# Image 1's input and its embedding in quarters, three constants ahead of it, the rest behind, and one order table for another, in a two-layer vision tower on eight cores

## The chip, the cores and the metric

The kernel runs as one program on the 8 NeuronCores of one Trainium2 chip, two dies of four cores each. Each core works on its own two images and talks to no other. A core has five engines with a queue each: PE (TensorE, matrix products), DVE (VectorE), ACT (ScalarE), POOL (GpSimd) and SP (SyncE, which here only issues DMA transfers). Each runs its instructions strictly in the order of its queue and waits on semaphores. The metric is the device time of the slowest core, in microseconds (us); smaller is better. 534.71 us is the median of three runs before the change (531.94 to 563.5).

## What is computed

A batch of 16 images, two for each core. The whole chain is

```
h = tok(x, W)                                   # patches along T, rfft, @ W.T: 1024 tokens of 64 channels
h = h + attn0(layernorm(h))                     # 8 heads of 8, causal, softmax, projection
h = h + moe(layernorm(h))                       # 16 experts, top 2, a layernorm inside
h = h + attn1(layernorm(h))                     # 4 heads of 16, not causal
h = h + slice_attention(layernorm(h))           # 8 heads, 64 slices
```

What the change touches most closely is the first line and the start of the second:

```
xp = jnp.pad(x, ((0, 0), (0, 0), (0, PAD), (0, 0)), mode='edge')
patches = xp[:, :, idx, :]                      # PATCH_LEN = 16, STRIDE = 8: 16 patches
xf = jnp.fft.rfft(patches, axis=-2, norm='ortho')
x_emb = jnp.concatenate([x_real, x_imag], axis=-1) @ W.T
...
qkv = x @ w_qkv + b_qkv
att = jnp.where(causal[None, None], q @ k.T / sqrt(HD), -inf);  att = softmax(att);  y = att @ v
```

## The kernel before

The phases are `tok` (embedding), `attn0`, `moe`, `attn1` and `slice`. Each has functions `sync`, `tensor`, `scalar`, `vector` and `gpsimd`, which hold a `step(what, b, arg)` for one engine; `b` is the image, 0 or 1. What sets the order is a list written out in `tower_order()` (L1656): every engine goes through this one list and issues what its own `step` has for each entry. So the list sets the order of each queue, and nothing else does.

**Embedding.** `sync` loads the weights `w18` and `dft` (370 KB), then image 0 in four pieces of 4 patches (640 KB and three of 512 KB), then `ii` (L226, L228). PE folds the Fourier matrix into W (L247), then multiplies each piece in fp32 (L261): for a piece of 4 patches 8 products of 256 columns, for a piece of 8 patches 8 of 512. The trace shows each fp32 product as two MATMUL records. ACT copies each piece to `tok_ab` (L289), where one buffer serves both images. "join" (L276) multiplies with `ii` and gives the tokens, which DVE copies to `h` (L305). `PIECES = (4, 2)`: image 1 comes in two halves (1152 and 1024 KB), each embedded in one step ("halves", 0 and 1), and its transfers stand behind the eleven constants of `attn0` in SP's queue.

**Start of attn0.** For image 0, each half of the tokens (`arg` 0, 1) goes through a layer norm in five DVE operations (L59, L61, L63, L65, L67), one root on POOL (L73) and one scaling on DVE (L123, "scale"). Then PE turns it (L718, "xt"), ACT copies, PE makes queries and keys (L725, "qk"), ACT adds the bias twice (L603 fp32, L604 bf16), and the fp32 values are split in three bf16 parts (L541, L542, L544): half 0 on DVE, half 1 on POOL. PE multiplies the values ("v", L748). "expand" (L742) spreads half 0's parts into the layout of the scores, by PE, ACT and DVE. From its start on the attention runs: "max0" and the list `FOUND0` say how many row maxima (PE product L662, DVE reduction L814; one is called a granule) are found ahead and in each of the 48 steps of attention; a step ("do" and "and") makes 4 score tiles on PE (L700), 4 exponentials on ACT (L584) and the products of the step before (L686).

**Image 1.** Its queries and keys go by way of DRAM: parts on POOL, three stores from SP and three from POOL (`stack`, L519), then loads ("fetch", L457, L458). Its first granules stand in step 13; steps 11 and 12 have none. `NCONST` is the semaphore count that the turn (PE), the bias (ACT) and the output bias (DVE) wait for: all nine plain constants.

## Time and profile before

| | us |
|---|---|
| median of 3 runs | 534.71 |
| the profiled execution | 534.25 |
| its span on the slowest core (core 4) | 532.5 |
| spans of cores 0 to 7 | 528.9, 527.1, 529.9, 525.9, 532.5, 531.7, 529.8, 527.0 |
| start of expand's first product (L742), cores 0 to 7 | 34.3, 32.8, 34.8, 33.5, 37.1, 37.1, 36.5, 34.5 |
| PE, DVE, ACT, POOL busy on core 4 | 454.2, 358.3, 278.7, 150.0 |

The span is the time from a core's first to its last instruction; the run's time is 1.75 us more than the longest span. "Busy" of an engine is the sum of its instructions without waits. In a row of the timeline stand start, duration, engine, line, operation, destination<-source, shape and count, and in brackets how long the engine had been idle and who released it. A transfer's row gives its size and the time from issue to landing.

### The profile page before, as it was taken

The page shows a single profiled execution, that of the slowest core. Times are in us where ns is not written, and L with a number is a line of the kernel's source. Part 1 is how long each engine was busy: PE and PEld are TensorE (multiplying, and loading weights), DVE is VectorE, ACT ScalarE, POOL GpSimd, SP SyncE. Part 2 cuts the span into 40 slices and gives each one's busy share as a digit, 9 for nine tenths or more (in the row PEclk, how much of TensorE's full clock was granted, in tenths as well). Part 3 has the DMA queues.
Part 4 walks back from the last instruction along what each step waited for, and adds up shares of the span by engine and source line. Part 5 has one row for each costly group of instructions (what it writes and reads, how often), then busy time and mean ns, then how long its engine had stood idle before and what let it go on. Part 6 is the DMA issues. An engine that isn't in the chain of part 4 may idle for free.

```text
span 532.5 us, 8041 instructions; the slowest of 8 cores (525.9 to 532.5 us)
## 1 busy us (share of the span) xinstructions
PE 454.2 (85%) x2882; PEld 188.5 (35%) x2882; DVE 358.3 (67%) x773; ACT 278.7 (52%) x569; POOL 150.0 (28%) x159
## 2 busy tenths in 40 slices
...
GB/s 228 211 4 117 172 2 2 61 133 81 3 1 2 1 3 1 0 1 1 1 86 71 84 1 1 121 1 0 159 23 3 1 2 1 0 0 2 2 20 21
DMA packets 17994, 21.65 MB, mean 41 GB/s; under 512 B 7363, under 2 KB 15211, under 8 KB 17570
## 3 DMA queue, kind: packets, MB, share of 16 engines
...
## 4 chain that ended last, share of the span: by engine, by line
PE 50%; DVE 23%; ACT 8%; DMA 7%; issue 5%; SPq 4%; POOL 2%; ACTq 0%; DVEq 0%; POOLq 0%
DVE attn_mxp L814 11%; PE banks L686 9%; PE banks L700 8%; PE banks L662 8%; PE banks L1106 5%; PE banks L1055 4%; DMA attn_ks<-attn_stack 3%; ACT attn_probs L584 3%; DMA tok_x<-tok_x_dram 2%; PE banks L261 2%; DMA attn_stack<-attn_parts 2%; DVE sl_ls L1644 2%; DVE sl_mx L1642 2%; SPq L519 1%; PE banks L1527 1%
## 5 line engine op out<-in xcount | busy, mean ns | idle before, releaser
L584 ACT ACTIVATE attn_probs<-banks 128x512 f32<-128x512 f32 (+3 forms) x320 | 150.8, 538 | 108.9 <-PE banks L700 59.3
L814 DVE TENSOR_REDUCE attn_mxp<-banks 128x1 f32<-128x512 f32 (+3 forms) x320 | 176.7, 603 | 26.4 <-PE banks L662 15.5
L662 PE MATMUL banks<-attn_ks,attn_qs 99*128 99x512 bf16 (+4 forms) x320 | 109.5, 371 | 19.0 <-DVE attn_mxp L814 13.1
L700 PE MATMUL banks<-attn_qs,attn_ks 99*128 99x512 bf16 (+4 forms) x320 | 98.4, 356 | 9.2 <-ACT attn_probs L584 7.1
L686 PE MATMUL banks<-attn_probs,attn_v 128*32 128x512 f32 (+3 forms) x640 | 76.7, 552 | 0.8 <-ACT attn_probs L584 0.6
L662 PEld LDWEIGHTS banks<-attn_ks,attn_qs 128*128 128x128 bf16 (+1 forms) x320 | 30.6, 99 | 92.7 <-DVE attn_mxp L814 72.6
L1035 ACT ACTIVATE moe_hs<-banks,moe_b 128x512 f32<-128x512 f32 x64 | 43.8, 688 | 36.1 <-PE banks L1106 35.6
L988 POOL TENSOR_TENSOR moe_yt<-moe_yt,moe_yw 128x512 f32<-128x512 f32 x28 | 35.9, 1281 | 94.6 <-DVE moe_yw L1156 93.8
L73 POOL TENSOR_TENSOR norm_stat<-norm_stat,norm_mhalf 128x4 f32<-128x4 f32 x16 | 16.4, 1032 | 143.0 <-DVE norm_stat L67 142.9
L1106 PE MATMUL banks<-norm_xt,moe_w1p 128*128 128x512 bf16 x192 | 53.3, 388 | 1.5 <-ACT attn_ot L575 0.8
L700 PEld LDWEIGHTS banks<-attn_qs,attn_ks 128*128 128x128 bf16 (+1 forms) x320 | 30.0, 99 | 69.3 <-ACT attn_probs L584 55.1
L1055 PE MATMUL banks<-moe_hs,moe_w 128*64 128x512 f32 x128 | 35.5, 633 | 3.1 <-DVE moe_yt L1152 3.1
L1106 PEld LDWEIGHTS banks<-norm_xt,moe_w1p 128*128 128x128 bf16 x192 | 16.5, 99 | 37.7 <-ACT moe_hs L1035 16.6
L665 PE MATMUL banks<-attn_mask,identb 128*128 128x128 bf16 x128 | 28.9, 234 | 0.0
L1318 POOL TENSOR_TENSOR sl_wn<-sl_es,sl_rs 128x512 f32<-128x512 f32 x16 | 16.9, 1058 | 34.0 <-DVE sl_rs L1579 34.0
L703 PE MATMUL banks<-attn_mask,identb 128*128 128x128 bf16 x128 | 26.2, 219 | 0.0
L1156 DVE TENSOR_TENSOR moe_yw<-banks,moe_ws 128x512 f32<-128x512 f32 x28 | 18.9, 685 | 10.1 <-PE banks L1055 10.0
L1044 ACT ACTIVATE moe_ws<-banks 128x512 f32<-128x512 f32 x32 | 19.0, 593 | 10.1 <-PE banks L1116 5.7
L261 PE MATMUL banks<-tok_x,tok_mw 128*64 128x256 f32 (+1 forms) x96 | 18.0, 539 | 5.3 <-DMA tok_x<-tok_x_dram 5.3
L1410 ACT ACTIVATE sl_es<-sl_ls 128x512 f32<-128x512 f32 x16 | 10.1, 630 | 20.3 <-DVE sl_ls L1644 18.6
L686 PEld LDWEIGHTS banks<-attn_probs,attn_v 128*32 128x32 f32 x640 | 12.7, 108 | 19.5 <-ACT attn_probs L584 10.3
L1642 DVE TENSOR_REDUCE sl_mx<-banks 128x8 f32<-128x512 f32 x16 | 10.9, 681 | 11.8 <-PE banks L1551 11.8
(211 smaller groups left out, 584.5 us busy)
## 6 DMA issues: line engine op xcount, KB each, us to landing
...
tok_x<-tok_x_dram SPq DMA_DIRECT2D x1, 1152.0 KB, 11.3
...
```

The lines of the kernel that those rows point to most:

```text
L261: r = pe.matmul(banks[64 * k:64 * k + 64, PIECE_BANKS[b][n], 0:64 * size], mw[:, k, j, :], xs[b][:, size * n + k:size * n + k + size, j, : ...
L584: act_e.activation(probs[:, GH * slot + j, 0:w], scores_t[:, n % SCORES, 0:w], ACT.Exp, scale=SCALE).then_inc(exp_done, 1)
L662: r = pe.matmul(out[:, 0:w], qs[b][0:K, qt // QT, hh // PACK, P * (qt % QT):P * (qt % QT) + P], ks[b][0:K, kh, hh, 0:w], start=True, stop= ...
L665: r = pe.matmul(out[:, w - P:w], identb[:], mask[:, 0, :], start=False, stop=True)
L686: r = pe.matmul(out_t[32 * j:32 * j + 32, q0 - 512 * qh:512], vv[b][:, kt, h0 + j, :], probs[:, GH * slot + j, 0:w], start=(kt == 0), stop ...
L700: r = pe.matmul(into, ks[b][0:K, kt // 4, h0 + j, P * (kt % 4):P * (kt % 4) + P], qs[b][0:K, qh, (h0 + j) // PACK, q0 - 512 * qh:512], sta ...
L703: r = pe.matmul(into[:, 0:P], identb[:], mask[:, 1, :], start=False, stop=True)
L814: dve.tensor_reduce(mxp[:, k % 4, j, qt % QT, kh:kh + 1], banks[:, plan.bank[n], 0:w], AX.X, ALU.max)\
L988: pool.tensor_tensor(yt[:, half, :], yt[:, half, :], yw[:, p % 2, :], ALU.add).then_inc(pair_added, 1)
L1035: a.activation(hs[:, s % 4, :], zb[:, s % 2, :], ACT.Relu, bias=b1[:, s % E:s % E + 1])\
L1055: r = pe.matmul(yb[64 * k:64 * k + 64, p % 2, :], w2[:, 2 * p % E + k, :], hs[:, (2 * p + k) % 4, :], start=True, stop=True, skip_group_ch ...
L1106: r = pe.matmul(zb[:, s % 2, :], w1p[w][:, e, :], x[b][:, 4 * half:4 * half + 4, :].rearrange("p t q -> p (t q)"), start=(k == 0), stop=(k ...
```

## The change

1. SP's queue. Behind image 0's input and `ii` come only `ident`, `wqk` and `bqk` (192.5 KB, counted by `s_const`), then image 1's input in four transfers, then the other eight constants of `attn0` (672.5 KB: `pickq` and `ones3` counted by `s_pick` as before, the six others by the new semaphore `s_later`).
2. Who waits: the turn and the bias on ACT wait for `s_const`, which is now three constants (two in attn1); "v" of image 0, the first "max0" and the output bias wait for `s_later`.
3. Image 1 is embedded in four steps of 4 patches ("quarter", 0 to 3) in PSUM banks 0, 1, 0, 1. Quarter 2 waits until ACT has copied quarter 0. The unused `keep_warm` and its wait go.
4. `tower_order`, `FOUND0` and `FOUND1` are new tables. The number of row maxima is the same.

```diff
-                for n in range(PIECES[b]):
-                    size = 16 // PIECES[b]
-                    rows = slice(size * n + 1 if n else 0, size * n + size + 1)
+                for n in range(4):
+                    rows = slice(4 * n + 1 if n else 0, 4 * n + 5)
                     sp.dma_start(xs[b][:, rows], io["x"][b][:, rows]).then_inc(x_loaded[b][n], 16)
...
-            elif what == "halves":
-                nh = arg
+            elif what == "quarter":
+                n = arg
                 if b:
-                    pe.wait_ge(ab_kept, through(b - 1, nh))
...
+                    pe.wait_ge(ab_kept, n + 1 if n < 2 else n + 3)
+                pe.wait_ge(x_loaded[b][n], 16)
...
+    loads = [(wqk, "wqk"), (bqk, "bqk")]
+    later = [(wv, "wv"), (bv, "bv"), (wp, "wp"), (bp, "bp")]
     if item == 0:
-        loads += [(ident, "ident"), (identb, "identb"), (mask, "mask")]
-    NCONST = 16 * len(loads)
+        loads = [(ident, "ident")] + loads
+        later = later[0:2] + [(identb, "identb"), (mask, "mask")] + later[2:]
+    NCONST, NLATER = 16 * len(loads), 16 * len(later)
...
             elif what == "v":
+                if b == 0:
+                    pe.wait_ge(s_later, NLATER)
...
     put("tok", 1, "load")
-    put("tok", 0, ("halves", 0), ("halves", 1), "join")
-    put("tok", 1, ("halves", 0))
...
+    put("attn0", 0, "later")
+    put("tok", 0, ("quarter", 0), ("quarter", 1), ("quarter", 2), ("quarter", 3), "join")
+    put("tok", 1, ("quarter", 0), ("quarter", 1), ("quarter", 2))
...
-FOUND0 = (14, 8, 6, 8, 2, 5, 4, 2, 6, 9, 4, 0, 0, 8, 0, 5, 5, 8, 5, 5, 1, 7, 3, 3, 7, 5, 1, 6, 2, 6, 3, 0, 4,
-          4, 5, 0, 3, 0, 0, 0, 0, 0, 0, 0, 0, 0, 0, 0)
+FOUND0 = (16, 7, 2, 6, 6, 6, 4, 2, 6, 9, 4, 0, 0, 13, 1, 0, 8, 3, 5, 6, 1, 5, 4, 3, 8, 5, 1, 8, 0, 5, 5, 1, 4,
+          2, 5, 0, 3, 0, 0, 0, 0, 0, 0, 0, 0, 0, 0, 0)
```

The first place is the start of PE's queue, from the embedding of image 0 (`tok_x0`) to "expand" (L742 before, L723 after). Before the change:

```order
L261 MATMUL banks<-tok_x0,tok_mw 64x256 x32
L276 MATMUL banks<-tok_ii,tok_ab 128x64 x8
L261 MATMUL banks<-tok_x1,tok_mw 64x512 x8
L718 MATMUL banks<-ident,attn_xn 128x128 x4
L725 MATMUL banks<-attn_xt,attn0_wqk 128x256 x4
L261 MATMUL banks<-tok_x1,tok_mw 64x512 x8
L748 MATMUL banks<-attn0_wv,attn_xt 128x128 x4
L742 MATMUL banks<-attn_parts,attn0_pickq 128x512 x12
```

The same place of PE's queue with the change:

```order
L239 MATMUL banks<-tok_x0,tok_mw 64x256 x32
L253 MATMUL banks<-tok_ii,tok_ab 128x64 x8
L239 MATMUL banks<-tok_x1,tok_mw 64x256 x24
L699 MATMUL banks<-ident,attn_xn 128x128 x4
L706 MATMUL banks<-attn_xt,attn0_wqk 128x256 x2
L239 MATMUL banks<-tok_x1,tok_mw 64x256 x8
L706 MATMUL banks<-attn_xt,attn0_wqk 128x256 x2
L731 MATMUL banks<-attn0_wv,attn_xt 128x128 x4
L723 MATMUL banks<-attn_parts,attn0_pickq 128x512 x12
```

Three quarters of image 1 now stand ahead of the turn, where half of it stood, and the last quarter stands between the two query-key products.

The second place is DVE's queue in the layer norm of image 0 (`attn_xn` is written by "scale"). Before the change the two halves of the tokens alternate:

```order
L59 TENSOR_REDUCE norm_stat<-h 128x4 x2
L61 SCALAR_TENSOR_TENSOR norm_xc<-norm_stat,h 128x256 x2
L63 TENSOR_TENSOR norm_xsq<-norm_xc 128x256 x2
L65 TENSOR_REDUCE norm_stat<-norm_xsq 128x4 x2
L67 TENSOR_SCALAR norm_stat<-norm_stat 128x4 x2
L123 SCALAR_TENSOR_TENSOR attn_xn<-norm_xc,norm_stat 128x256 x2
```

The same place of DVE's queue with the change:

```order
L59 TENSOR_REDUCE norm_stat<-h 128x4
L61 SCALAR_TENSOR_TENSOR norm_xc<-norm_stat,h 128x256
L63 TENSOR_TENSOR norm_xsq<-norm_xc 128x256
L59 TENSOR_REDUCE norm_stat<-h 128x4
L65 TENSOR_REDUCE norm_stat<-norm_xsq 128x4
L67 TENSOR_SCALAR norm_stat<-norm_stat 128x4
L123 SCALAR_TENSOR_TENSOR attn_xn<-norm_xc,norm_stat 128x256
L61 SCALAR_TENSOR_TENSOR norm_xc<-norm_stat,h 128x256
L63 TENSOR_TENSOR norm_xsq<-norm_xc 128x256
L65 TENSOR_REDUCE norm_stat<-norm_xsq 128x4
L67 TENSOR_SCALAR norm_stat<-norm_stat 128x4
L123 SCALAR_TENSOR_TENSOR attn_xn<-norm_xc,norm_stat 128x256
```

Half 0 is now scaled before the last four operations of half 1 begin.

The third place is PE's queue where image 1's turn (L718 before, L699 after) and its first query-key product (L725 before, L706 after) stand, in steps 7 and 8 of image 0's attention. Before the change:

```order
L718 MATMUL banks<-ident,attn_xn 128x128 x2
L686 MATMUL banks<-attn_probs,attn_v0 32x128 x4
L662 MATMUL banks<-attn_ks0,attn_qs0 128x128
L665 MATMUL banks<-attn_mask,identb 128x128
L662 MATMUL banks<-attn_ks0,attn_qs0 128x128
L665 MATMUL banks<-attn_mask,identb 128x128
L700 MATMUL banks<-attn_qs0,attn_ks0 128x512
L662 MATMUL banks<-attn_ks0,attn_qs0 128x128
L665 MATMUL banks<-attn_mask,identb 128x128
L725 MATMUL banks<-attn_xt,attn0_wqk 128x256 x2
```

The same place with the change:

```order
L699 MATMUL banks<-ident,attn_xn 128x128 x2
L681 MATMUL banks<-attn_qs0,attn_ks0 128x512 x2
L643 MATMUL banks<-attn_ks0,attn_qs0 128x512 x2
L681 MATMUL banks<-attn_qs0,attn_ks0 128x512
L643 MATMUL banks<-attn_ks0,attn_qs0 128x512
L706 MATMUL banks<-attn_xt,attn0_wqk 128x256 x2
L667 MATMUL banks<-attn_probs,attn_v0 32x128 x4
```

The product stood behind the step's last row maxima and now stands ahead of the products that open its second part.

## Rows read from the trace of the kernel before

**Rows 1.** L742 on two cores: durations ns min/median/max, first to last start (us).
```profile
core 1 of [0, 1, 2, 3, 4, 5, 6, 7], span 527.1 us
L742 PE MATMUL banks<-attn_parts,attn_pickq x24: 372/376/631, 32.8 to 48.5; 64*128 64x512 bf16 x24
...
core 4 of [0, 1, 2, 3, 4, 5, 6, 7], span 532.5 us
L742 PE MATMUL banks<-attn_parts,attn_pickq x24: 372/376/627, 37.1 to 52.9; 64*128 64x512 bf16 x24
```

**Rows 2.** Transfers of core 4, issued 1.2 to 13.4 us: size, us to landing.
```profile
tok_x<-tok_x_dram SPq DMA_DIRECT2D x1, 640.0 KB, 8.4
...
tok_x<-tok_x_dram SPq DMA_DIRECT2D x1, 1152.0 KB, 11.3
tok_x<-tok_x_dram SPq DMA_DIRECT2D x1, 1024.0 KB, 13.2
...
attn_pickq<-attn_pickq_dram SPq DMA_DIRECT2D x1, 384.0 KB, 3.8
...
attn_ones<-attn_ones_dram SPq DMA_DIRECT2D x1, 0.5 KB, 7.5
```

**Rows 3.** SP's timeline on core 4, issues alone (columns as above).
```profile
11.14 0.43 SPq L475 DMA_DIRECT2D attn_pickq<-attn_pickq_dram  x1
11.61 0.67 SPq L476 DMA_DIRECT2D attn_ones<-attn_ones_dram  x1
12.32 1.11 SPq L226 DMA_DIRECT2D tok_x<-tok_x_dram  x2
```

**Rows 4.** The timeline of core 4, 17 to 38 us, all engines.
```profile
17.43 0.60 ACT L289 ACTIVATE tok_ab<-banks 128x256 f32<-128x256 f32 x1 [1.13 <-PE banks L261]
...
19.90 1.97 PE L276 MATMUL banks<-tok_ii,tok_ab 128*128 128x64 f32 x16 [0.79 <-ACT tok_ab L289]
...
22.25 0.74 DVE L59 TENSOR_REDUCE norm_stat<-h 128x4 f32<-128x256 f32 x2
...
23.77 5.35 PE L261 MATMUL banks<-tok_x,tok_mw 128*64 128x512 f32 x16 [1.90 <-DMA tok_x<-tok_x_dram]
...
25.14 2.01 POOL L73 TENSOR_TENSOR norm_stat<-norm_stat,norm_mhalf 128x4 f32<-128x4 f32 x2 [12.82 <-DVE norm_stat L67]
...
27.19 0.43 DVE L123 SCALAR_TENSOR_TENSOR attn_xn<-norm_xc,norm_stat 128x256 f32<-128x256 f32 x1 [0.56 <-POOL norm_stat L73]
...
29.05 0.66 PE L718 MATMUL banks<-ident,attn_xn 128*128 128x128 f32 x4
...
30.52 1.99 PE L725 MATMUL banks<-attn_xt,attn_wqk 128*128 128x256 f32 x8 [0.81 <-ACT attn_xt L591]
32.33 0.68 ACT L604 ACTIVATE attn_parts<-banks,attn_bqk 128x512 bf16<-128x512 f32 x1
...
32.44 3.65 PE L261 MATMUL banks<-tok_x,tok_mw 128*64 128x512 f32 x16
...
33.65 0.68 DVE L542 TENSOR_TENSOR attn_rest<-attn_qk,attn_parts 128x512 f32<-128x512 f32 x1
34.24 1.16 POOL L541 TENSOR_TENSOR attn_parts<-attn_qk,attn_parts 128x512 bf16<-128x512 f32 x1 [7.09 <-ACT attn_parts L604]
34.44 1.51 DVE L544 TENSOR_TENSOR attn_parts<-attn_rest,attn_parts 128x512 bf16<-128x512 f32 x1
...
36.02 1.16 PE L748 MATMUL banks<-attn_wv,attn_xt 128*128 128x128 f32 x8
```

**Rows 5.** Core 4 by stretch: length, busy us (instructions) by engine, clock, DMA.
```profile
24.00:28.00 4.00, 4.00 (x12) 1.36 (x10) 2.04 (x7) 0.00 (x0) 2.01 (x2) 0.57 0.03 13
...
104.20:112.20 8.00, 6.38 (x44) 3.04 (x42) 1.33 (x8) 5.65 (x11) 3.55 (x4) 1.00 0.51 122
113.00:144.80 31.80, 30.59 (x250) 13.32 (x249) 27.19 (x63) 18.52 (x46) 19.91 (x26) 1.00 0.30 66
```

**Rows 6.** PE's timeline on core 4 at image 1's first keys.
```profile
112.86 0.22 PE L662 MATMUL banks<-attn_ks,attn_qs 128*128 128x128 bf16 x1 [0.51 <-DMA attn_ks<-attn_stack]
```

452 lines of the change are left out of this document (224 added, 228 removed).

## The prediction

> **What bounds the kernel now.** I read the spans of all cores first, then PE's timeline from the start, then the chain that ended last. Two things are to be seen.
>
> First, the start decides a core's time. Core 1 begins "expand" (the first product that needs image 0's split queries) at 32.8 us and spans 527.1 us; core 4 begins it at 37.1 and spans 532.5 [rows 1]. From there to the end core 1 takes 527.1 - 32.8 = 494.3 us and core 4 532.5 - 37.1 = 495.4. With the table of starts above, all eight cores lie between 492.4 and 495.4: who starts 4 us late ends about 4 us late, and the slowest core is the one that counts.
>
> Second, why core 4 is late. PE ends the join at 19.90 + 1.97 = 21.87 and then idles 1.90 us for image 1's input; the first half takes 5.35 us, the second only 3.65 for the same 16 records [rows 4]. The turn of image 0, whose input was scaled early, starts only at 29.05. On core 4 image 1's two transfers are issued from 12.32 [rows 3] and land 11.3 and 13.2 us after their issue, near 23.6 and 26 us [rows 2]. After 24 us PE's granted clock is 0.57 of full on average, so mostly the lower level, 1.2 GHz, behind that idle stretch [rows 5].
>
> Later the chain of waits passes through image 1's keys: in 104.2 to 112.2 DVE is busy 1.33 of 8.00 us and PE 6.38 [rows 5], and PE waits 0.51 us for the keys' transfer [rows 6].
>
> **The change, part by part, on core 4.**
>
> *Input order.* Image 1 moves ahead of 672.5 KB of constants. Its first quarter ends after 370 + 2176 + 32 + 192.5 + 640 = about 3410 KB of the queue, where `pickq` ended before (3442 KB). `pickq` landed 3.8 us after 11.14, so at 14.9; `ones3`, next to it, at 11.61 + 7.5 = 19.1 [rows 2, 3]. I take the late one. The last quarter has 672.5 KB less ahead of it. Between landings near 10.0 (1010 KB: 1.61 + 8.4) and 26.1 (5618 KB) the queue moved about 286 KB per us, so it comes 2.35 us earlier, near 23.8, and quarter 2 near 22. PE asks for quarters 0, 1, 2, 3 at 21.9, 23.6, 25.3 and about 30: no wait is left. The deferred constants end where image 1 ended, near 26; "v" is reached at 33, so that new wait costs nothing. Were it late, expand and the first maxima would stand behind it.
>
> The Trainium skill, "DMA: Bandwidth & Descriptors", section "Queues, rings and completion order", says that each DMA engine takes descriptors in ring order but that a semaphore is complete only with the slowest engine. The spread between 14.9 and 19.1 agrees.
>
> *Quarters on PE.* A quarter costs what an image 0 piece costs: ACT's copy of one comes 0.60 + 1.13 = 1.73 us after the last [rows 4]. Three end at 21.87 + 5.2 = 27.1. Before, one half ended at 29.12. The work is the same: 4 x 1.73 = 6.9 against 2 x 3.65 = 7.3 at full clock. ACT has two copies more of 0.60 against 1.04; they lie beside PE.
>
> *Layer norm on DVE.* Two interleaved operations took 0.65 to 0.67; one that waits for the one before starts about 0.44 after it (duration near 0.41). Half 0: from 22.25 five operations and half 1's first between, to 24.45, root 1.0 on POOL [rows 4], scale at 25.6 instead of 26.2. Half 1: DVE waits out that root, then four operations from 25.9 to 27.5, root, scale from 28.6 to 29.0. Before it started at 27.19 [rows 4]. So half 1 is 1.4 us later, and now it is what comes late: turn of half 0 at 27.1 (was 29.05), of half 1 at 29.1 (was about 29.4).
>
> *To expand.* Query-key product of half 0 (half of 1.99) 29.5 to 30.5; quarter 3 to 32.2; second product to 33.1; "v" 1.16 to 34.3; ACT's two of 0.69 and 0.68 behind the second product end at 34.5, and expand needs them (bank 4). Half 0's parts on DVE: 31.9 + 0.69 + 0.68 + 0.68 = 34.0, if the last is not slowed. Before, it took 1.51 where its like took 0.68, while POOL worked from 34.24 [rows 4]; now POOL starts its parts at 34.5, after it. The Trainium skill, "GPSIMD Engine Reference", section "Specifications", says that VectorE and GpSimd share SBUF interfaces where DVE reads two SBUF operands; by it the last operation takes 0.68, against the row 1.51. At 1.51 the parts end at 34.8 and expand starts 0.4 later.
>
> Expand starts at 34.5 instead of 37.1: **-2.6 us** on core 4. On core 1 the same sum, counted from its join at 18.2, gives 32.8: no gain. The start gain thus falls to the slow cores only, and core 4 at 529.9 stays the slowest by a little: core 0, which began expand at 34.3 already, spans 528.9 (table above).
>
> *Image 1's keys.* The product stands 3 or 4 maxima and one group of products earlier. It starts a serial line over POOL, DRAM and back, so the keys come some 2 us sooner against the steps around them. At least the wait of 0.51 goes [rows 6]; at most all PE idle in 104.2 to 112.2, 8.00 - 6.38 = 1.62 [rows 5]. Nearer the first, since ACT and the row copies fill the rest: **-0.8 us**. Behind it PE is busy 30.59 of 31.80 us [rows 5], so step 13's 13 granules in place of 8 find little slack: 0 to +2.5 (5 x 0.70 less the 1 us in which DVE idled); I take 0, as later steps have as many fewer.
>
> *The other tables.* The same instructions from 120 us on in a slightly other order; POOL's order is almost the same. Nothing removes an instruction. I take 0 with bounds of -3 and +2.
>
> *Sum.* The profiled run took 534.25 (span 532.5 plus 1.75). 534.25 - 2.6 - 0.8 = 530.85; I say **530.8**. The median 534.7 is 0.5 above that run, so this is -0.7%.
>
> **Rivals.**
>
> *A. The idle moves and the clock falls later.* PE now idles from about 27.4 to 29.1, nearly the 1.90 us ahead of the low stretch of before. If the clock is at 1.2 GHz through one stretch like that at 24, quarter 3 takes 5.35 - 3.65 = 1.7 us more: 532.5. Against it: PE works without a break from 10.1 to 27.4 now. The Trainium skill, "TensorE: Matmul & The Clock Gate", says the clock starts low and falls back after idling; the low stretch in the row agrees, and the rule speaks against leaving any such hole. 0.2.
>
> *B. The same, all the way: slower.* If the low clock lasts from quarter 3 to "v", the 1.73 + 1.0 + 1.16 us of PE work double, +3.9, and expand starts at 38.4, 1.3 us after today's, with the maxima behind it also late. With the step-13 price of 2.5: 534.25 + 1.3 + 2.5 = 538; without, 535.5, so above 534.25 as soon as the low stretch exceeds the gap plus quarter 3 and the first product. Against it: DVE, not PE, sets the first 40 us of maxima. 0.12.
>
> *C. Nothing moves.* The last copy on ACT or input that still lands late (quarter 2 after 27) eats the start's gain: 533.5 to 535. For it: landings on the eight cores differ by 3 us. 0.13.
>
> *D. More is gained.* The new order also closes waits in moe or attn1, up to the bound of 3 us, and the key line gives 1.6: 526 to 528. 0.15.
>
> **How the numbers follow.** Forecast 0.4 (529 to 532). Range: leaving out the far end of B and of D, 526.5 to 535.5. Within 2% means 524.0 to 545.4, about what a measurement of this kernel can tell from no change. Only something beyond D is faster than that: 0.05; slower 0.03; same 0.92.
>
> **What would show it.** Right: no wait of PE for `tok_x` after 12 us; three quarters ending 7.2 us after the join starts, at a granted clock of 1.00; half 1's scale near 28.6; expand at 34.0 to 35 on cores 2, 4, 5, 6 and unchanged on 1, 3, 7; POOL's parts after DVE's; no wait for `attn_ks` near 110; from expand to the end 492 to 495 us. Wrong: a clock of 0.5 between 29 and 34; expand later than 36 on any core; a rest that differs from 494 by more than 3 us.

## The result, and the profile after

The changed kernel is slower by a little, where the prediction had it 0.7% faster. Ratio to the kernel before **1.0063 [1.0036, 1.0090]**; median 541.83 us (535.3 to 550.96, 11 executions) beside 535.34 us (531.94 to 563.5). In some executions of every kernel here cores of one die show a lower granted clock, as cores 4 and 5 (0.91) do in the profiled execution of the kernel after; ratios and mean spans leave such executions out, medians don't, and traces are read on the other, undisturbed cores. Of 534.71 us the ratio makes 538.1 us, above the range of 526.5 to 535.5.

The spans of three cores of the kernel after; then the first product of expand on two of them, in the columns of [rows 1]:

```profile
core 2: 529.1 us, clock 0.968
core 3: 533.0 us, clock 0.961
...
core 7: 528.3 us, clock 0.968
```
```profile
core 2 of [0, 1, 2, 3, 4, 5, 6, 7], span 529.1 us
...
L723 PE MATMUL banks<-attn_parts,attn_pickq x24: 372/484/631, 32.2 to 48.6; 64*128 64x512 bf16 x24
...
core 3 of [0, 1, 2, 3, 4, 5, 6, 7], span 533.0 us
...
L723 PE MATMUL banks<-attn_parts,attn_pickq x24: 372/376/631, 34.3 to 50.1; 64*128 64x512 bf16 x24
```

Core 3 begins expand at 34.3 us and needs 533.0 - 34.3 = 498.7 us more (the six undisturbed cores 494.6 to 499.1); before, all cores needed 492.4 to 495.4 behind that point [rows 1]. So the way to expand got shorter on the slow cores and the rest took more than that back. The start, on core 2 of the kernel after, timeline of 14 to 36 us, all engines (answers to [rows 4]):

```profile
17.24 1.97 PE L253 MATMUL banks<-tok_ii,tok_ab 128*128 128x64 f32 x16 [0.79 <-ACT tok_ab L265]
...
19.14 5.40 PE L239 MATMUL banks<-tok_x,tok_mw 128*64 128x256 f32 x48
...
25.92 0.42 DVE L123 SCALAR_TENSOR_TENSOR attn_xn<-norm_xc,norm_stat 128x256 f32<-128x256 f32 x1 [1.12 <-POOL norm_stat L73]
...
27.70 1.95 PE L239 MATMUL banks<-tok_x,tok_mw 128*64 128x256 f32 x16
...
30.56 0.69 DVE L525 TENSOR_TENSOR attn_parts<-attn_rest,attn_parts 128x512 bf16<-128x512 f32 x1
...
32.15 1.16 POOL L522 TENSOR_TENSOR attn_parts<-attn_qk,attn_parts 128x512 bf16<-128x512 f32 x1 [6.26 <-ACT attn_parts L585]
32.22 1.45 PE L723 MATMUL banks<-attn_parts,attn_pickq 64*128 64x512 bf16 x9 [0.62 <-ACT attn_parts L585]
```

PE goes from the join into three quarters with no idle time; quarter 3 takes 1.95 us; expand begins 32.22 - 17.24 = 14.98 us after the join's start. It is 15.0 on every undisturbed core, where before it was 14.6 to 17.6: a gain of 2.1 to 2.7 us on four cores, a loss of up to 0.4 on the others, 1.1 us in the mean. Now core 3 by stretch, in the columns of [rows 5], the first an answer to its first row; the fourth runs from the start of step 24 into step 26, the fifth is step 27:

```profile
24.00:28.00 4.00, 2.99 (x28) 1.64 (x23) 1.77 (x5) 1.42 (x3) 1.98 (x2) 1.00 0.00 2
29.00:34.00 5.00, 4.68 (x32) 3.19 (x31) 2.27 (x4) 3.38 (x6) 0.00 (x0) 1.00 0.00 0
109.90:115.90 6.00, 4.17 (x27) 1.54 (x26) 2.06 (x7) 1.86 (x5) 5.46 (x8) 0.74 0.72 148
144.90:153.50 8.60, 7.80 (x75) 4.35 (x76) 6.48 (x18) 5.61 (x14) 0.00 (x0) 1.00 0.00 0
154.90:159.30 4.40, 3.71 (x29) 1.91 (x28) 4.33 (x8) 1.02 (x6) 0.00 (x0) 1.00 0.00 0
```

The clock is 1.00 up to expand (before 0.57 in 24 to 28). The trouble comes later: in 109.9 to 115.9 PE is busy only 4.17 of 6.00 us, at a granted clock of 0.74. PE's timeline there (the answer to [rows 6]) and at step 24:

```profile
111.95 0.22 PE L643 MATMUL banks<-attn_ks,attn_qs 128*128 128x128 bf16 x1 [1.83 <-DMA attn_ks<-attn_stack]
...
148.35 0.66 PE L774 MATMUL banks<-ident,attn_ot 128*128 128x128 f32 x4 [0.76 <-ACT attn_ot L556]
```

The wait for image 1's keys, 0.51 us on core 4 before and meant to go, is 1.83 us. It is 1.2 to 2.1 us on five of the six undisturbed cores and 0.3 on core 6. Behind it core 3 alone falls to the lower clock; core 1, whose wait was 1.3 us, does steps 13 to 24 in 1.8 us less. Core 3 by stretch:

```profile
112.80:116.20 3.40, 3.40 (x19) 1.23 (x18) 1.51 (x5) 0.39 (x1) 3.19 (x4) 0.51 0.68 148
```

To see where the rest went I cut each core's trace at the start of ScalarE's first exponential (L565) of a step; steps 0 to 23 of attn0 are image 0's, 24 to 47 image 1's. Length of each stretch in us, least to most over the undisturbed cores:

| stretch | before | after | change |
|---|---|---|---|
| join to expand | 14.6 to 17.6 | 15.0 | +0.4 to -2.7 |
| expand to step 0 | 21.5 to 21.9 | 21.7 to 22.8 | 0 to +0.9 |
| steps 0 to 13 | 53.3 to 53.5 | 54.4 to 55.0 | +1.0 to +1.6 |
| steps 13 to 24 | 32.6 | 31.7 to 34.6 | -0.9 to +2.0 |
| steps 24 to 36 | 35.0 | 37.4 | +2.4 |
| steps 36 to 47 | 26.9 | 27.4 | +0.5 |
| step 47 to attn1's step 48 | 141.8 to 142.8 | 139.5 to 142.1 | about -2 |
| attn1's steps 48 to 60 | 45.4 to 47.3 | 45.4 to 49.8 | +1.3 in the mean |
| attn1's steps 60 to 72 | 39.9 | 38.4 to 39.0 | -0.9 to -1.5 |

The loss is in attn0, a gain of some 2 us lies behind it. The stretches from step 24 on belong to what the prediction called the other tables. Steps 24 to 36, the largest loss, on core 7, before and after:

```profile
142.10:177.20 35.10, 33.55 (x287) 16.44 (x285) 31.01 (x75) 24.44 (x61) 5.92 (x8) 1.00 0.01 2
142.80:180.20 37.40, 34.07 (x284) 16.38 (x283) 31.32 (x76) 24.87 (x60) 5.89 (x8) 1.00 0.01 1
```

PE was busy 96% of this stage before. Of the added 2.3 us 1.8 are idle time of PE, at full clock.

### The profile page after: what moved, and what is told of

Read it like the earlier page. It is cut to its first block, busy times and chain, and to the rows that moved or that the text cites. A ratio compares the mean times of both kernels' runs of the same rounds, so it can differ in the third digit from the quotient of the medians.

```text
span 544.0 us, 8114 instructions; the slowest of 8 cores (528.3 to 544.0 us)
## 1 busy us (share of the span) xinstructions
PE 471.8 (87%) x2914; PEld 198.2 (36%) x2914; DVE 354.6 (65%) x773; ACT 280.2 (51%) x571; POOL 149.8 (28%) x159
## 4 chain that ended last, share of the span: by engine, by line
PE 59%; DVE 19%; ACT 6%; DMA 6%; issue 4%; POOL 2%; SPq 2%; ACTq 0%; DVEq 0%; POOLq 0%
PE banks L667 11%; PE banks L643 10%; PE banks L681 10%; DVE attn_mxp L799 8%; PE banks L1091 5%; PE banks L1040 4%; DMA attn_ks<-attn_stack 2%; ACT attn_probs L565 2%; PE banks L239 2%; PE banks L706 2%; PE banks L1512 2%; DMA tok_x<-tok_x_dram 1%; PE banks L646 1%; DVE sl_mx L1627 1%; DVE sl_ls L1629 1%
## 5 line engine op out<-in xcount | busy, mean ns | idle before, releaser
L565 ACT ACTIVATE attn_probs<-banks 128x512 f32<-128x512 f32 (+3 forms) x320 | 151.3, 539 | 118.0 <-PE banks L681 59.1
L643 PE MATMUL banks<-attn_ks,attn_qs 99*128 99x512 bf16 (+4 forms) x320 | 115.4, 395 | 18.1 <-DVE attn_mxp L799 9.4
L681 PE MATMUL banks<-attn_qs,attn_ks 99*128 99x512 bf16 (+4 forms) x320 | 102.9, 373 | 11.1 <-ACT attn_probs L565 6.8
L667 PE MATMUL banks<-attn_probs,attn_v 128*32 128x512 f32 (+3 forms) x640 | 81.0, 580 | 1.0 <-ACT attn_probs L565 0.6
L643 PEld LDWEIGHTS banks<-attn_ks,attn_qs 128*128 128x128 bf16 (+1 forms) x320 | 32.2, 103 | 91.7 <-DVE attn_mxp L799 65.2
L1020 ACT ACTIVATE moe_hs<-banks,moe_b 128x512 f32<-128x512 f32 x64 | 44.0, 690 | 36.4 <-PE banks L1091 36.0
L681 PEld LDWEIGHTS banks<-attn_qs,attn_ks 128*128 128x128 bf16 (+1 forms) x320 | 30.9, 101 | 75.2 <-ACT attn_probs L565 56.8
L1091 PE MATMUL banks<-norm_xt,moe_w1p 128*128 128x512 bf16 x192 | 52.1, 381 | 0.8 <-ACT attn_ot L556 0.8
L646 PE MATMUL banks<-attn_mask,identb 128*128 128x128 bf16 x128 | 30.3, 248 | 0.0
L684 PE MATMUL banks<-attn_mask,identb 128*128 128x128 bf16 x128 | 28.1, 234 | 0.0
L239 PE MATMUL banks<-tok_x,tok_mw 128*64 128x256 f32 x128 | 17.5, 438 | 3.0 <-DMA tok_x<-tok_x_dram 3.0
```

The source lines that it names most:

```text
L239: r = pe.matmul(banks[64 * k:64 * k + 64, QUARTER_BANKS[b][n], 0:256], mw[:, k, j, :], xs[b][:, 4 * n + k:4 * n + k + 4, j, :], start=(j = ...
L565: act_e.activation(probs[:, GH * slot + j, 0:w], scores_t[:, n % SCORES, 0:w], ACT.Exp, scale=SCALE).then_inc(exp_done, 1)
L643: r = pe.matmul(out[:, 0:w], qs[b][0:K, qt // QT, hh // PACK, P * (qt % QT):P * (qt % QT) + P], ks[b][0:K, kh, hh, 0:w], start=True, stop= ...
L646: r = pe.matmul(out[:, w - P:w], identb[:], mask[:, 0, :], start=False, stop=True)
L667: r = pe.matmul(out_t[32 * j:32 * j + 32, q0 - 512 * qh:512], vv[b][:, kt, h0 + j, :], probs[:, GH * slot + j, 0:w], start=(kt == 0), stop ...
L681: r = pe.matmul(into, ks[b][0:K, kt // 4, h0 + j, P * (kt % 4):P * (kt % 4) + P], qs[b][0:K, qh, (h0 + j) // PACK, q0 - 512 * qh:512], sta ...
```

## The experiments

Two theories at first. **Theory 1**: the new start is a gain and the new order and granules of attn0 cost more than it. **Theory 2**: the new start itself makes what follows slower. Beside each ratio stands the mean of the spans of all eight cores, which scatters less than the slowest core: 529.8 us for the kernel before in the first eight comparisons, 529.3 in the next four, 529.5 in the last three; the kernel after has 531.6. The standard error of such a mean is 0.1 to 0.3 us, that of the kernel after, with six executions, 0.5; a difference of two is thus uncertain by some 0.6 us, by 1.0 where the kernel after is one of them.

**new_start_old_tables.** The changed kernel; behind the start all of the order, `FOUND0` and `FOUND1` are those of before.

```diff
-FOUND0 = (16, 7, 2, 6, 6, 6, 4, 2, 6, 9, 4, 0, 0, 13, 1, 0, 8, 3, 5, 6, 1, 5, 4, 3, 8, 5, 1, 8, 0, 5, 5, 1, 4,
+FOUND0 = (14, 8, 6, 8, 2, 5, 4, 2, 6, 9, 4, 0, 0, 8, 0, 5, 5, 8, 5, 5, 1, 7, 3, 3, 7, 5, 1, 6, 2, 6, 3, 0, 4,
...
-FOUND1 = (0, 5, 2, 0, 5, 0, 0, 3, 3, 7, 11, 4, 5, 5, 3, 5, 2, 3, 3, 4, 6, 0, 0, 0, 0, 0, 0, 0, 0, 0, 0, 0)
+FOUND1 = (0, 6, 1, 4, 2, 0, 1, 4, 1, 6, 9, 8, 4, 1, 4, 5, 1, 3, 6, 4, 6, 0, 0, 0, 0, 0, 0, 0, 0, 0, 0, 0)
```

> The changed kernel's start (input order, three constants first, quarters, its order up to the last maximum found ahead) with the order table and FOUND0, FOUND1 of before from there on. Theory 1, the start is good and attn0's new table is what costs: expand 15.0 us after image 0's join on all cores, first exponential 22 us after that, then the stages of before (53.4, 32.6, 35.0, 26.9 us for the stretches of attn0 that end with the exponentials of steps 13, 24, 36, 47); about 531 us, ratio 0.99 to 1.0. Theory 2, the start itself does the harm further on (a later PE clock, DMA or semaphore state): those stages are longer than before by 1 to 2 us each, about 536.

Measured: 0.9989 [0.9965, 1.0013], cores' mean 530.0 us. Expand at 15.0 us after the join on all cores and steps 24 to 36 back at 35.0, but no gain in the end, neither at the slowest core nor in the mean. Steps 13 to 24 take 32.3 us on three cores and 34.0 to 35.6 on the five others, with the same work. Neither theory had steps 13 to 24 longer on some cores alone; it is taken up with fetch_earlier.

**old_attn0_in_new.** The changed kernel with attn0's steps and `FOUND0` of before; start and all behind attn0 as changed.

```diff
+    put("attn0", 1, ("do", 2))
     put("attn0", 0, ("sec", 3))
-    put("attn0", 1, ("do", 1))
+    put("attn0", 1, ("and", 2))
```

> The changed kernel, with attn0's steps (order table from the first step to the last, and FOUND0) as before. Theory 1: attn0's stages come back to 53.4, 32.6, 35.0, 26.9 (were 54.5, 33, 37.4, 27.4), the stretch from step 47 to attn1's first exponential stays near 140 and attn1's steps 12 to 24 at 38.4: 527 to 529 us, ratio about 0.99. Theory 2: no gain over the changed kernel, 536 to 538.

Measured: 533.06 us, **0.9939 [0.9914, 0.9964]**, mean 527.3 us (-2.5). Steps 24 to 36 are 35.0 us. It is faster than both kernels; attn0's tables turn 0.9939 into 1.0063. The 527 to 529 us of Theory 1 are not reached.

**old_found0_in_new, new_found0_old_order.** Only the granules (`FOUND0`) of before in the changed order; and the reverse, attn0's order of before with the changed granules.

```diff
-FOUND0 = (16, 7, 2, 6, 6, 6, 4, 2, 6, 9, 4, 0, 0, 13, 1, 0, 8, 3, 5, 6, 1, 5, 4, 3, 8, 5, 1, 8, 0, 5, 5, 1, 4,
+FOUND0 = (14, 8, 6, 8, 2, 5, 4, 2, 6, 9, 4, 0, 0, 8, 0, 5, 5, 8, 5, 5, 1, 7, 3, 3, 7, 5, 1, 6, 2, 6, 3, 0, 4,
```

> The changed kernel with nothing but FOUND0, how many row maxima each step finds, as before; the order table stays new. Theory 1a, the shifted maxima do it: the stretch of steps 24 to 36 falls from 37.4 to 35.0 us and steps 0 to 13 from 54.5 to 53.4; ratio about 0.99 to the changed kernel. Theory 1b, the places of the small pieces (turns of outputs, projections, layer norms) do it: 37 us stay, 538.

> The changed kernel with attn0's order table as before but the new FOUND0: the other half of the same question. Theory 1a, maxima: steps 24 to 36 stay at 37 us. Theory 1b, places of the pieces: 35 us.

Measured: 1.0044 [1.0021, 1.0068] and 1.0023 [0.9999, 1.0047]; means +2.3 and +1.5 us. Steps 24 to 36 are 36.5 and 36.4 us: order and granules have about half of that loss each. Steps 0 to 13 are 55.5 to 57.8 us in both, worse than with either matched pair, and there the granted clock falls to 0.50 where it was 1.00: on all cores of the first for 6.8 us, beginning between 81 and 86 us, on four cores of the second for 3.4 us near 80.

**new_img0_old_img1, old_img0_new_img1.** attn0 cut between steps 23 and 24: only image 1's half as before; only image 0's half as before. The entries of `FOUND0` go with their half, step 24 having 8 in the first and 7 in the second, which keeps their sum.

```diff
-FOUND0 = (16, 7, 2, 6, 6, 6, 4, 2, 6, 9, 4, 0, 0, 13, 1, 0, 8, 3, 5, 6, 1, 5, 4, 3, 8, 5, 1, 8, 0, 5, 5, 1, 4,
+FOUND0 = (16, 7, 2, 6, 6, 6, 4, 2, 6, 9, 4, 0, 0, 13, 1, 0, 8, 3, 5, 6, 1, 5, 4, 3, 8, 5, 1, 6, 2, 6, 3, 0, 4, 4, 5, 0, 3, 0, 0, 0, 0, 0, 0, 0, 0, 0, 0, 0, 0)
```

> The changed kernel, in which only the second half of attn0's steps (image 1's 24 steps with image 0's projection among them) goes back to the order and the granules per step of before; the first half (image 0's 24 steps) stays as changed. The two halves meet at the same set of work done. With all of attn0 as before the ratio to the kernel before was 0.9939 (533.06 us); with all of it changed 1.0063. Theory H2 (the loss sits in image 1's steps, where the last quarter of image 0's scores and its transposes stand half a step later than the projection wants and PE's gaps open): steps 24 to 36 fall from 37.4 back to 35.0 us, 36 to 47 to 27.2, while steps 0 to 13 keep their 54.4 to 55.0; time near 534.5, ratio 0.997 to 0.999. Rival H1 (the loss sits in image 0's steps and is only passed on): steps 24 to 36 stay at 37 and the ratio stays near 1.005.

> The counterpart: the changed kernel with only image 0's 24 steps of attn0 as before; image 1's 24 steps stay as changed. H2: steps 24 to 36 stay at 37.4 us on all cores and steps 0 to 13 return to 53.4 to 54; time near 537.5, ratio 1.003 to 1.006. H1: steps 24 to 36 return to 35.0 and the ratio is that of all of attn0 as before, 0.994.

Measured: 0.9991 [0.9967, 1.0015], mean 528.8 (-1.0); and 1.0017 [0.9993, 1.0041], mean 530.2 (+0.4). Against the -2.5 of old_attn0_in_new the new steps of image 0 cost 1.5 us and those of image 1 2.9; together 4.4, and with both the kernel after stands 531.6 - 527.3 = 4.3 above. Within that uncertainty the two losses add. Steps 24 to 36: 35.3 and 37.2 us; steps 0 to 13: 54.5 to 55.0 and mostly 53.4 to 53.9.

**old_start_new_rest.** The kernel before in all, but for the order behind attn0 and `FOUND1`, which are the changed ones.

```diff
-FOUND1 = (0, 6, 1, 4, 2, 0, 1, 4, 1, 6, 9, 8, 4, 1, 4, 5, 1, 3, 6, 4, 6, 0, 0, 0, 0, 0, 0, 0, 0, 0, 0, 0)
+FOUND1 = (0, 5, 2, 0, 5, 0, 0, 3, 3, 7, 11, 4, 5, 5, 3, 5, 2, 3, 3, 4, 6, 0, 0, 0, 0, 0, 0, 0, 0, 0, 0, 0)
```

> The kernel before with its own start and its own attn0 steps, and only what follows attn0 (moe, attn1 and the end) in the changed order, with the changed granules for attn1. Theory R (the later part gains 2.5 to 3.5 us by itself and the start gives almost nothing at the slowest core): about 532.5, ratio 0.993 to 0.996, the same as with the new start. Theory S (start and later part each give something, and add): the new start with the new later part gave 0.9939 and the new start alone 0.9989, so the later part alone gives 0.995 to 0.998, near 534.

Measured: 0.9970 [0.9949, 0.9992], mean 527.4 (-2.4). The order behind attn0 is a gain by itself. The ratio lies where Theory S had it, but by the means the new start adds nothing (527.3 with it), as in new_start_old_tables and as Theory R had it.

**fetch_earlier.** Why does the new start not pay? In new_start_old_tables, core 1, the DMA of 98 to 105 us, which holds the write of image 1's half 0 to DRAM (the first line: busy share of the 16 DMA engines in 40 slices; last column: us from issue to landing), and of the waits of 95 to 117 us that for the keys:

```profile
DMA  0000000000698998999988999744203010000000
...
q8 instruction: 1, 0.02, 0.9%
...
attn_stack<-attn_parts SPq DMA_DIRECT2D x1, 64.0 KB, 5.7
attn_stack<-attn_parts POOLq DMA_DIRECT2D x1, 64.0 KB, 5.3
```
```profile
PE banks L643 <- DMA attn_ks<-attn_stack: 2.4, 1, 2.4
```

The kernel before, core 1, the same stretch counted from the write (95.6 to 102.6 us):

```profile
DMA  0000000000798998979999999664000010000005
...
attn_stack<-attn_parts SPq DMA_DIRECT2D x1, 64.0 KB, 3.6
attn_stack<-attn_parts POOLq DMA_DIRECT2D x1, 64.0 KB, 3.2
```

All the other transfers of the write take alike (3.0, 3.6, 3.4 to 3.5). The last 64 KB land 2.1 us later, behind a tail in which few of the engines work, and in the same stretch there is a transfer of the kind "instruction", 16 KB, that the kernel before does not have there. The trace has 23 such transfers in each kernel; between the first of them TensorE executes 268, 238, 286, 205 instructions (core 1 before), some 256 on the mean, which says that its code comes in by DMA, 16 KB at a time. The quarters put 32 more pairs of weight load and product ahead of this point (the trace has 2914 in place of 2882). So the fifth fetch of the trace, 9.8 to 11.5 us behind the write's first issue before, came some 64 instructions sooner, into the write's tail. (The expectations call it the seventh.) SP's wait for the whole write is what the fetch of the keys stands behind. From the first write's issue to that fetch of `attn_stack` it takes 5.0 to 5.1 us on all cores before, 5.5 to 7.1 in new_start_old_tables, with the code fetch 4.8 to 5.1 us behind the write's issue; and 6.7 to 7.2 on five undisturbed cores of the kernel after, but 5.1 on core 6, where the fetch is 4.6 us behind it. SP's wait for the write on its cores 7 and 6:

```profile
SPq L510 <- DMA attn_stack<-attn_parts: 4.4, 1, 4.4
...
SPq L510 <- DMA attn_stack<-attn_parts: 2.4, 1, 2.4
```

So a fetch in the tail can hold the write up and need not. The edit of fetch_earlier adds dummy instructions ahead of everything on TensorE:

```diff
             if what == "load" and b == 0:
+                pe.wait_ge(norm.consts_set, 4)
+                zeros = norm.x12[:].rearrange("p t k c -> p (t k c)")
+                for _ in range(40):
+                    pe.matmul(banks[:, 5, 0:64], zeros[:, 0:P], zeros[:, 0:64], start=True, stop=True)
                 pe.wait_ge(s_const, 32)
```

> The new start with all other tables as before (ratio 0.9989, 535.88 us) and 40 pairs of dummy TensorE instructions (64 columns of zeros into an unused bank) ahead of everything on that engine. They change nothing but the place in the program at which each 16 KB block of TensorE's instructions is fetched (one per about 256 instructions, a transfer of 0.9 to 1.0 us that shows in the trace as a transfer of kind instruction). Theory F (in five of eight cores of the new start such a fetch begins 4.8 to 5.0 us after the first write of image 1's half 0 to DRAM, sits ahead of the last packets of that write on one DMA engine, and makes SP's wait for it 7.1 us instead of 5.0; PE then waits 2.4 us for the keys at step 13): with the fetch some 80 instructions, about 5 us, earlier it ends before the write's data moves, the write is back at 5.0 to 5.2 us on all eight cores, steps 13 to 24 take 32.3 to 32.6 us on all of them, and the time is 533 to 534.5, ratio 0.994 to 0.998. Rival G (the write is late because the eight cores now reach it at nearly the same time and share the DRAM): the spread of 5.5 to 7.1 us stays and the ratio stays 0.998 to 1.001.

Measured: 0.9966 [0.9934, 0.9999], mean 528.5 (-1.3). Core 1, DMA of 95.6 to 102.6 us:

```profile
DMA  0000000000799999999999999664000010000001
...
attn_stack<-attn_parts SPq DMA_DIRECT2D x1, 64.0 KB, 3.6
attn_stack<-attn_parts POOLq DMA_DIRECT2D x1, 64.0 KB, 3.2
```

No instruction transfer of TensorE is in that stretch (it now lies 2.5 to 2.8 us ahead of the write), the landings are those of before to the tenth, the write is over after 5.0 to 5.2 us on all eight cores, and steps 13 to 24 take 32.1 to 32.3 us on all of them. Theory F holds. Against the rival, eight cores on the DRAM at one time, speaks new_fetch_earlier below: there the writes of the six undisturbed cores begin 97.3 to 98.6 us after each core's start, nearly as close together as in new_start_old_tables (97.5 to 98.5), and none is long. The code fetch took 1.5 us in the mean (530.0 to 528.5), as much as steps 13 to 24 fell by (33.7 to 32.3 in the mean of the cores), and all that the new start had gained. The Trainium skill, "DMA: Bandwidth & Descriptors", says in its section "Queues, rings and completion order" that each DMA engine takes packets of its queues in turn. Its section "Why a DMA increments its semaphore by 16 and not by 1" says that the engines of one transfer finish independently and that only the full count means that all has landed. By these rules one fetch on one engine can hold up the whole write. The trace agrees in that the last part lands 2.1 us late; that is more than the 0.9 to 1.6 us of the fetch itself, and what the rest is no run here shows.

**old_attn0_fetch_earlier, new_fetch_earlier.** The same lines in old_attn0_in_new and in the changed kernel.

```diff
+                for _ in range(40):
+                    pe.matmul(banks[:, 5, 0:64], zeros[:, 0:P], zeros[:, 0:64], start=True, stop=True)
```

> The changed kernel with all of attn0's steps as before (ratio 0.9939) and the 40 pairs of dummy TensorE instructions at the start, which put the seventh fetch of that engine's code ahead of the write of image 1's half 0. Theory F: the write is seen after 5.0 to 5.2 us on all eight cores (5.0 to 7.0 without the dummies), steps 13 to 24 take 32.3 us on all of them (up to 34.9 without), and the slowest core gains 1 to 2.5 us: 531 to 532, ratio 0.989 to 0.993. Rival (other fetches, moved by the same 80 instructions, now stand ahead of other transfers): steps 13 to 24 are uniform but the ratio stays at 0.994 or above.

> The changed kernel as it is, with the same 40 pairs of dummy instructions at the start. Theory F and H together (two losses that have nothing to do with each other): the write is seen after 5.0 to 5.2 us on all cores (now 5.0 to 7.2), steps 13 to 24 fall to 32 or less on all cores, but steps 0 to 13 keep 54.4 and steps 24 to 36 keep 37.4 us; ratio 1.002 to 1.005 (1.0063 without). Rival (the code fetch is the whole reason that the change is slower): ratio 0.996 to 0.999, as the same dummies gave with the tables of before.

Measured: 0.9938 [0.9912, 0.9964] and 1.0022 [0.9985, 1.0059]; means 525.5 (-3.8) and 529.5 (+0.2). In both the write is over after 5.0 to 5.3 us on all cores and steps 13 to 24 are 32.1 to 33.0 and, on the undisturbed cores, 31.6 to 31.7. Against the kernel before, the mean falls by another 1.3 us (-2.5 to -3.8) and 1.8 us (+2.0 to +0.2). The ratio of the first did not fall beside 0.9939, as the rival said; with intervals of 0.5% this run can't tell a gain of 0.25% at the slowest core from none. The second shows that the code fetch is a part of the loss and not the whole: steps 24 to 36 stay at 37.4. The two together, from one set of executions, price attn0's tables once more, now without the fetch: 529.5 - 525.5 = 4.0 us. In new_fetch_earlier PE waits for the keys 0.2 to 0.3 us on two of the six undisturbed cores and not at all on four, and its steps 13 to 24 are 1.0 us shorter than in the kernel before.

The equal start has an exception. PE's timeline on core 0 of old_attn0_fetch_earlier, behind the join:

```profile
19.37 7.09 PE L243 MATMUL banks<-tok_x,tok_mw 128*64 128x256 f32 x48 [1.02 <-DMA tok_x<-tok_x_dram]
```

The input landed late in spite of its new place, the three quarters take 7.09 us in place of 5.40, and expand begins 16.6 us after the join.

**sec3_later.** In the changed kernel the last quarter of image 0's normalisation and the first turn of its output one step later, as before.

```diff
-    do("attn0", 1, 0, 1)
+    do("attn0", 1, 0, 2)
+    put("attn0", 1, ("do", 2))
     put("attn0", 0, ("sec", 3))
-    put("attn0", 1, ("do", 1))
+    put("attn0", 1, ("and", 2))
     put("attn0", 0, ("yt", 0))
-    put("attn0", 1, ("and", 1))
-    do("attn0", 1, 2, 3)
```

> The changed kernel in which only the last quarter of image 0's score normalisation (sec 3, with PE's transposes of it) and the first turn of its output (yt 0) go back one step, to behind step 26 of attn0, where they stood before. Now PE waits 0.76 us for ScalarE's output ahead of those transposes. Theory H3 (the order's share of the 2.2 us in image 1's steps is this one wait and what queues behind it): steps 24 to 36 fall from 37.4 to 36.4 us, which is what the whole order of before gave with the changed granules; ratio 1.003 to 1.005. Rival (the share comes from the projection or the maxima's place instead): 37.0 or more stays, ratio 1.006.

Measured: 1.0023 [0.9997, 1.0049], mean 529.8 (+0.5). Steps 24 to 36: 36.4 us on all eight cores, H3's number. PE's timeline, core 7:

```profile
151.70 0.61 PE L774 MATMUL banks<-ident,attn_ot 128*128 128x128 f32 x4
```

The idle time of 0.76 us ahead of the transposes is gone; step 24 falls from 4.28 to 3.14 us, step 25 from 3.34 to 2.84, step 26 rises by 0.7.

**quarters_only.** new_start_old_tables with image 1's input behind the constants again.

```diff
-    put("tok", 1, "load")
     put("attn0", 0, "later")
+    put("tok", 1, "load")
```

> The kernel new_start_old_tables with image 1's input issued behind all of attn0's constants again, as before; the embedding stays in quarters. It tells which half of the new start moves expand. Theory I (the input's place does it): PE waits for image 1's quarters again on the cores whose input lands late, and expand begins 16 to 17.5 us after the join starts there, 15.0 elsewhere; time as new_start_old_tables or up to 1.5 us more, ratio 0.998 to 1.002. Rival Q (quarters alone do it): expand at 15.0 us after the join on all eight cores and no wait of PE for the input between the join and expand.

Measured: 1.0020 [0.9995, 1.0046], mean 530.2 (+0.9). PE's timeline, core 7:

```profile
20.60 1.97 PE L253 MATMUL banks<-tok_ii,tok_ab 128*128 128x64 f32 x16 [0.79 <-ACT tok_ab L265]
22.50 5.40 PE L239 MATMUL banks<-tok_x,tok_mw 128*64 128x256 f32 x48
...
31.05 1.95 PE L239 MATMUL banks<-tok_x,tok_mw 128*64 128x256 f32 x16
...
35.57 1.45 PE L723 MATMUL banks<-attn_parts,attn_pickq 64*128 64x512 bf16 x9 [0.62 <-ACT attn_parts L585]
```

No wait for the input, and expand 15.0 us after the join on all eight cores: rival Q. In this trace the quarters do it alone and the input's place doesn't move expand. The mean span is nonetheless 0.7 us further above that of the kernel before than in new_start_old_tables (+0.9 beside +0.2), about the uncertainty of such a difference; the stretches don't show from where.

**sec3_and_step27.** sec3_later with two maxima moved from step 27 to 28.

```diff
-FOUND0 = (16, 7, 2, 6, 6, 6, 4, 2, 6, 9, 4, 0, 0, 13, 1, 0, 8, 3, 5, 6, 1, 5, 4, 3, 8, 5, 1, 8, 0, 5, 5, 1, 4,
+FOUND0 = (16, 7, 2, 6, 6, 6, 4, 2, 6, 9, 4, 0, 0, 13, 1, 0, 8, 3, 5, 6, 1, 5, 4, 3, 8, 5, 1, 6, 2, 5, 5, 1, 4,
```

> sec3_later (steps 24 to 36 in 36.4 us, ratio 1.0023), with two maxima more taken out of step 27 of attn0 and put into step 28 (8 and 0 become 6 and 2, as before). Step 27 now takes 4.34 to 4.39 us with VectorE busy 4.23 of them, where the kernel before took 2.87. Theory T (the other half of image 1's loss is this overfull step, in which VectorE and not TensorE is the bound): step 27 falls to about 3.1, step 28 rises by 0.3, steps 24 to 36 take 35.2 to 35.6; ratio 1.000 to 1.001. Rival (the maxima only move and step 28 grows by what 27 loses): 36.2 or more.

Measured: 1.0014 [0.9994, 1.0034], mean 529.3 (-0.2). Steps 24 to 36: 35.6 us. Core 1 by stretch, steps 24 to 26 and step 27:

```profile
142.60:151.40 8.80, 8.76 (x87) 4.90 (x86) 6.84 (x18) 5.68 (x14) 0.00 (x0) 1.00 0.00 0
151.40:154.30 2.90, 2.90 (x27) 1.58 (x24) 2.77 (x6) 1.03 (x6) 0.00 (x0) 1.00 0.00 0
```

Step 27 is 2.90 us with PE busy throughout; in the kernel after it is 4.40 us with DVE busy 4.33 and PE 3.71. Eight granules made that one step wait for DVE; steps 28 and 29 grew by 0.4 and 0.3.

**step13_lighter.** The changed kernel with five granules of step 13 in step 15.

```diff
-FOUND0 = (16, 7, 2, 6, 6, 6, 4, 2, 6, 9, 4, 0, 0, 13, 1, 0, 8, 3, 5, 6, 1, 5, 4, 3, 8, 5, 1, 8, 0, 5, 5, 1, 4,
+FOUND0 = (16, 7, 2, 6, 6, 6, 4, 2, 6, 9, 4, 0, 0, 8, 1, 5, 8, 3, 5, 6, 1, 5, 4, 3, 8, 5, 1, 8, 0, 5, 5, 1, 4,
```

> The changed kernel (1.0063) with five granules of step 13 moved to step 15 (13, 1, 0 become 8, 1, 5, in all 14 as now). This prices the term that the prediction put between 0 and 2.5 us and took as 0. Theory P (it costs: 12 maxima in step 13 make it 5.98 us against 4.11 with 8, and steps 14 to 16 give back only part): steps 13 to 24 fall by 0.5 to 1.5 us at each length of the write to DRAM; ratio 1.003 to 1.005. Rival Z (steps 14 to 16 gave all of it back, and the term was rightly 0): steps 13 to 24 within 0.3 us of now (31.6 where the write takes 5.1 us, 33 to 34.6 where it takes 7).

Measured: 1.0023 [0.9995, 1.0050], mean 530.6 (+1.1, the kernel after 531.6). The write takes 7.0 to 7.2 us on all cores here, and steps 13 to 24 take 32.8 to 32.9 us on six of them; the two cores of the kernel after with a write of 7.2 us took 33.5. On the other two, at 34.3 and 34.6, the clock falls to 0.50 for 3.4 us near 114 us. A number without the long write comes with the next run.

**all_mended.** The three mends and the dummy instructions together on the changed kernel.

```diff
-FOUND0 = (16, 7, 2, 6, 6, 6, 4, 2, 6, 9, 4, 0, 0, 13, 1, 0, 8, 3, 5, 6, 1, 5, 4, 3, 8, 5, 1, 8, 0, 5, 5, 1, 4,
+FOUND0 = (16, 7, 2, 6, 6, 6, 4, 2, 6, 9, 4, 0, 0, 8, 1, 5, 8, 3, 5, 6, 1, 5, 4, 3, 8, 5, 1, 6, 2, 5, 5, 1, 4,
```

> All of it together on the changed kernel: sec 3 and yt 0 one step later, steps 27 and 28 with 6 and 2, steps 13 to 15 with 8, 1, 5, and the 40 pairs of dummy instructions that move the code fetch ahead of the write. If the causes add (mean over cores: order and granules of image 1's steps 2.2, the code fetch 1.5), the ratio is 0.995 to 0.998, with steps 0 to 13 still at 54.4 to 55.0, steps 13 to 24 at 31.6 or less on all cores, steps 24 to 36 at 35.2 to 35.6. If something of the change is still unaccounted for, it stays at 1.000 or above.

Measured: 0.9971 [0.9946, 0.9996], mean 526.5 (-3.0). The write is over after 5.0 to 5.3 us, steps 13 to 24 take 30.9 to 31.0 us on all cores (31.6 to 31.7 in new_fetch_earlier: step 13's granules cost 0.7), steps 24 to 36 35.6. Against the kernel after the mean fell by 5.1 us. Four edits give the changed kernel a gain after all, without a change to its start, moe or attn1.

## Why the prediction was wrong, point by point

By means over the cores, against the kernel before: start -1.3 (fetch_earlier), the code fetch that it moved +1.5, attn0's tables +4.3 (4.0 with the fetch moved away in both), the order behind attn0 -2.4. That is +2.1 where 531.6 - 529.6 = +2.0 was measured (529.6: the three values of before together). The kernel after stands on both sides of this sum, as +4.3 is measured from it; what the sum does test is that start, fetch and later order make -2.2 where old_attn0_in_new has -2.5. The prediction spoke of the slowest core: its ratio says +3.4 us [+1.9, +4.8], and for what that has beyond +2.0 these runs have no cause.

- *Start decides a core's time.* True of the one trace it was read from, and no rule. In fetch_earlier all eight cores begin expand 15.0 us after the join and take steps 13 to 24 in 32.1 to 32.3, yet their spans run from 526.2 to 532.4; attn1's steps 48 to 60 alone differ by 2.7 us. So -2.6 was no price for the slowest core. The expected effect on expand did come: -2.1 to -2.7 us on the four slow cores, +0.3 to +0.4 on cores 1, 3 and 7, -1.1 in the mean, and the steps to expand came out within 0.4 us: no wait for `tok_x`; three quarters end 24.54 - 17.24 = 7.3 us after the join's start (7.2); half 1's scale at 25.92, 8.7 behind it (8.7); DVE's last part 0.69 us with POOL starting after it; clock 1.00; expand 15.0 behind the join (14.6).
- *Rival A, a clock that falls later.* It did not come at quarter 3, but it came behind expand. Core 4 before, then core 2 after, in the columns of [rows 5]:

```profile
41.30:44.70 3.40, 3.39 (x19) 1.74 (x20) 3.27 (x10) 0.00 (x0) 0.00 (x0) 0.50 0.46 135
44.70:51.50 6.80, 4.99 (x35) 3.04 (x33) 5.11 (x14) 0.62 (x2) 0.00 (x0) 1.00 0.52 118
51.50:58.30 6.80, 5.53 (x27) 2.48 (x27) 5.71 (x14) 1.39 (x3) 0.00 (x0) 0.50 0.30 61
...
45.00:55.00 10.00, 9.07 (x40) 4.00 (x41) 7.12 (x16) 2.18 (x5) 0.00 (x0) 0.50 0.56 140
```

  Before, the clock was low for 3.4 and 6.8 us with full speed between (core 1: once for 6.8); now it is low for 10.2 us in one piece on three of six cores. Over the undisturbed cores of all 17 traces, expand to step 0 takes 22.2 to 23.1 us where there is such a piece (62 cores) and 21.5 to 22.2 where there is none (70). With the old start 2 of 16 cores have it, with the new one 60 of 116. That goes together on every core, but no run set it on purpose. A core that has it needs 0.8 us more on average, and over all cores expand to step 0 grew by 0.5 us with the new start, about half of the 1.1 that it gained.
- *Input order.* The last quarter was expected near 23.8 and asked for only near 30, so by the prediction's own numbers its place could hardly matter. For the start of expand quarters_only shows that it doesn't. What matters is that the halves, which needed transfers of 1152 and 1024 KB to be whole, were cut.
- ***Image 1's keys*, -0.8: failed.** The step moved the product and counted on the serial line over POOL, DRAM and back keeping its length. On five of the six undisturbed cores the write in it grew from 5.0 us to between 6.7 and 7.2, since a code fetch came into its tail, and the wait of 0.51 us became 1.83 on core 3. The "2 us sooner" did not come either: the write begins 12.5 us ahead of step 13 where it was 11.7, so 0.8 sooner. With the fetch out of the way that was enough: the wait is 0.3 us or none in new_fetch_earlier, as forecast. That an added instruction on an engine also moves its code fetches stood in no step and no rival.
- *Step 13's granules, 0 to +2.5, taken as 0: mis-sized.* They cost 0.7 us.
- ***The other tables*, taken as 0 with -3 and +2: the step that failed most.** "Nothing removes an instruction" is true and says nothing on waits. The order behind attn0 gave -2.4, much of what rival D asked for. But attn0's was lumped in with it, and cost 4.3: 1.5 in image 0's steps (step 13's 0.7 among them), 2.9 in image 1's. Of the latter, by the length of steps 24 to 36, 1.0 is sec 3 placed one step too close behind the ScalarE work that it needs (0.76 us of idle time for PE), and 0.8 the eight granules of step 27, where DVE bounds. The term also began at 120 us, so the new order of steps 0 to 13, 1.1 us longer, had no term at all. Net of step 13 the tables come to 4.3 - 0.7 - 2.4 = +1.2, inside the bounds of -3 and +2; what was wrong was to take 0. Rows of the kernel before could have warned: PE was busy 30.59 of 31.80 us behind the keys [rows 5], and 33.55 of 35.10 in steps 24 to 36, so a wait put in there had hardly any slack to vanish in.
- *Range.* 535.5 was set by rival B, whose mechanism, a low clock from quarter 3 to "v", did not come. The sum with step 13 and the tables both at their upper bounds, 530.85 + 2.5 + 2 = 535.35, fills it; it had no room for a start that gives the slowest core less than 2.6 and for keys that come later. The slower result came from places to which no rival was assigned.

Open stays: where the 1.1 us of steps 0 to 13 come from (on core 7 steps 0 to 7 take 2.1 us more and steps 8 to 12 1.1 less; half an exchange makes it worse); where some 1 us of the 4.0 that attn0's tables cost lies, as attn0's own stretches show only 2.8; why a fetch at the same distance makes the write 5.1, 5.5 or 7.1 us long; and what decides which core gets the 10.2 us of low clock in one piece.
